# The latent attention's first sample is prepared inside the cross attention's last steps, and VectorE rotates its keys

**Profiler page.** How to read it: one execution, slowest core, us unless ns; L and a number is a source line. 1 busy time by engine, 2 the same in 40 slices (tenths; PEclk the granted TensorE clock), 3 DMA queues, 4 the chain that set the end, 5 groups by cost and what they waited for, 6 DMA issues and landing times. The chain is left out here.

```text
span 2416.0 us, 41818 instructions
## 1 busy us (share of the span) xinstructions
PE 2207.5 (91%) x17150; PEld 1806.7 (75%) x17150; DVE 1367.3 (57%) x2335; ACT 1007.9 (42%) x1781; POOL 866.0 (36%) x738
## 2 busy tenths in 40 slices
PE   5988898689889999999999999999699998789995
PEld 4666665344468889999999888998577776779994
DVE  7778876588863334433543344344444453677676
ACT  3786423377732323222322232222345543335552
POOL 3333332465522222222322222322454543025543
PEclk9999999899989999999999999999899998899998
DMA  6454102100021012110111121110000000247766
GB/s 244 161 174 133 49 1 106 53 1 1 1 79 70 36 36 70 70 36 30 68 70 36 36 94 36 36 36 1 27 2 2 2 2 2 101 162 279 287 232 234
DMA packets 45213, 186.89 MB, mean 77 GB/s; under 512 B 6753, under 2 KB 6753, under 8 KB 38625
## 3 DMA queue, kind: packets, MB, share of 16 engines
q1 hardware_dynamic: 37984, 161.16, 18.6%
q0 software_dynamic: 7040, 23.07, 2.8%
HBM read 153.80 MB, written 30.41 MB: 76 GB/s over the span
## 5 line engine op out<-in xcount | busy, mean ns | idle before, releaser
L247 POOL TENSOR_TENSOR c_prob<-c_prob,c_inv_mass 128x512 f32<-128x512 f32 x128 | 130.4, 1040 | 435.8 <-DVE c_inv_mass L239 435.8
L229 ACT ACTIVATE c_prob<-c_s_ps,c_neg_peak 128x256 f32<-128x256 f32 x256 | 118.0, 473 | 360.7 <-DVE c_neg_peak L218 360.7
L47 PE MATMUL c_ring<-c_xt_lo,bc_wq_hi 128*128 128x256 f32 x512 | 151.0, 295 | 5.4 <-POOL c_xt_lo L1657 5.4
L47 PE MATMUL c_ring<-c_ctx_lo,c_w_hi 128*128 128x256 f32 x512 | 145.9, 285 | 0.0
L48 PE MATMUL c_ring<-c_xt_hi,bc_wq_hi 128*128 128x256 f32 x512 | 145.1, 283 | 0.0
L49 PE MATMUL c_ring<-c_xt_hi,bc_wq_lo 128*128 128x256 f32 x512 | 144.9, 283 | 0.0
L48 PE MATMUL c_ring<-c_ctx_hi,c_w_hi 128*128 128x256 f32 x512 | 143.3, 280 | 0.0
L49 PE MATMUL c_ring<-c_ctx_hi,c_w_lo 128*128 128x256 f32 x512 | 143.1, 279 | 0.0
L1661 POOL TENSOR_TENSOR c_ctx_lo<-c_ctx_f,c_ctx_hi 128x1024 fp32r<-128x1024 f32 x32 | 78.4, 2449 | 167.2 <-ACT c_ctx_hi L1819 167.2
L525 POOL TENSOR_TENSOR a_fold<-a_prob 128x1024 f32<-128x1024 f32 x32 | 76.3, 2384 | 151.2 <-ACT a_prob L841 149.4
L203 PE MATMUL c_s_ps<-c_kt,c_qt 128*128 128x256 f32 x512 | 121.7, 381 | 4.0 <-ACT c_prob L229 4.0
(11 more groups left out here) (516 smaller groups left out, 7119.4 us busy)
## 6 DMA issues: line engine op xcount, KB each, us to landing
x_res<-b_w SPq DMA_DIRECT2D x48, 512.0 KB, 4.8
e_raw<-e_w SPq DMA_DIRECT2D x16, 1536.0 KB, 6.9
bc_raw<-c_w SPq DMA_DIRECT2D x16, 1024.0 KB, 6.0
c_ctx_f<-ctx_t SPq DMA_DIRECT2D x32, 512.0 KB, 3.5
c_xt_f<-xnt_scratch SPq DMA_DIRECT2D x24, 512.0 KB, 3.3
h_res<-e_w SPq DMA_DIRECT2D x8, 1536.0 KB, 7.1
wq_scratch<-x_res SPq DMA_DIRECT2D x24, 256.0 KB, 2.5
ab_wq<-wq_scratch SPq DMA_DIRECT2D x3, 2048.0 KB, 12.4
```

The lines of the kernel that those rows point to most:

```text
L47: pe.matmul(out, lhs[0], rhs[1], start=first, stop=False)
L229: ins = act.activation(self.prob[:, u % 2, j, 0:w], self.s_ps[:, j, 0:w], ACT.Exp, bias=self.neg_peak[:, u % 2, j:j + 1], scale=self.scale ...
L247: pool.tensor_tensor(part, part, self.inv_mass[:, u % 2, js].unsqueeze(2).to_broadcast([P, 2, w]), ALU.mult).then_inc(self.prob_done, 1)
```

**Old kernel.**

| what | before |
|---|---|
| median of the runs | 2423.63 us |
| the profiled execution's own time, its span | 2417.7 us, 2416.0 us |
| TensorE busy over the span | 2207.5 us (91%) |
| granted TensorE clock, mean | 0.962 |
| cross attention: first matmul of the last step's scores | 1686.37 us |
| cross attention: last matmul issued, last VectorE write of x ends | 1710.77, 1711.95 us |
| latent attention: first instructions of its block | 1712.86 us |
| GpSimd: one rotation of q or k (four instructions, L2110 to L2114) | 2.4 to 2.7 us |
| VectorE: sample 7's statistics and scales (L1493 to L1524) | 1726.77 to 1733.69 us |
| TensorE busy in 1713 to 1722, 1722 to 1728, 1741 to 1762 us | 2.40 of 9, 6.00 of 6, 16.33 of 21 us |
| granted clock in the same three stretches | 0.57, 0.79, 0.82 |
| TensorE busy in 1762 to 1798 us (a full turn) | 35.76 of 36 us |

**Task.**

```python
x = x + tanh(g_xattn[1]) * _L1_xattn_ref(_layernorm(x), ctx_2048, Wq, Wk, Wv, Wo)
# then, on y = _layernorm(x), per sample of 256 tokens:
def attention(x, kv_d_w, q_d_w, k_u_w, v_u_w, q_u_w, rope_k_w, rope_q_w, o_w):   # x = rmsnorm(y, ln1_w)
    kv_d, q_d = x @ kv_d_w, x @ q_d_w                      # latents, 128 wide
    k_p, q_p, v = kv_d @ k_u_w, q_d @ q_u_w, kv_d @ v_u_w
    k_r = apply_rope(x @ rope_k_w, cos, sin)               # keys' rotary part, from x itself
    q_r = apply_rope(q_d @ rope_q_w, cos, sin)
    ...  # 16 heads of 32, causal softmax, out @ o_w
h = y + attention(...)
out = h + moe(rmsnorm(h, ln2_w), ...)
```

**Change tried.** In the cross attention, sample 0's row scales are found in step 27, its rotary weights are loaded at step 28, its rows are normalised at the end of step 29 and scaled in step 30. In the last step TensorE turns the rows (`turn_rows`) between the two halves of the scores and makes the latents (`latents`) between the weighting and the output projection; ScalarE and VectorE split the results. The rotary weights are split there by ScalarE and GpSimd. The latent attention starts at turn -1 with the projections from the latents; VectorE rotates sample 0's keys, and GpSimd only its queries. The output weights are split by ScalarE at the end of turn -1, the statistics of sample 7 move from turn -1 to turn 0, and sample 1's inputs are turned after the first chunk of scores.

```diff
 cross_attention
+                if s == LATENT + 3:                                   # SP, step 28
+                    sp.wait_ge(latent_lo_done, 2)
+                    sp.dma_start(rope_raw, latent_w[:, sum(LATENT_PARTS):sum(LATENT_PARTS) + ROPE]).then_inc(rope_in, 16)
...
+            pool.wait_ge(rope_hi_done, 1)                             # GpSimd, after the last step
+            pool.tensor_tensor(handed.late_lo[:, 0:ROPE], rope_raw, f32(handed.late_hi[:, 0:ROPE]), ALU.subtract)
...
+            def turn_rows(t):
+                pe.wait_ge(scaled, 1)
+                def emit(bank):
+                    for c in range(C):
+                        mm = pe.transpose(bank[:, c * P:(c + 1) * P], rows[:, t, c * P:(c + 1) * P], ident[:, :])
+                    return mm
+                use(f"d{t}", LAST, emit)
+            def latents():
+                pe.wait_ge(latent_lo_done, 1)
+                await_free(pe, "d0", LAST)
+                await_free(pe, "d1", LAST)
+                def emit(bank):
+                    for n, w in enumerate((kv_d, q_d)):
+                        for c in range(C):
+                            mm = split_product(pe, bank[:, n * SEQ:(n + 1) * SEQ], (w[0][:, c, :], w[1][:, c, :]),
+                                               (xt_hi[:, c, :], xt_lo[:, c, :]), c == 0, c == C - 1)
+                    return mm
+                use("dl", LAST, emit)
...
                 if now:
                     scores(s, 0)
+                if s == LAST:
+                    turn_rows(0)
+                    turn_rows(1)
...
                 if nxt:
                     values(s + 1, 1)
+                if s == LAST:
+                    latents()
                 if now:
                     await_weights(s, WO)
...
+            def first_rows():                                         # ScalarE, end of step 29
+                act.wait_ge(scales_done, 1)
+                act.wait_ge(latent_lo_done, 2)
+                for t in range(TB):
+                    act.activation(rows[:, t, :], x_res[:, t, :], ACT.Identity, bias=handed.shift[:, t:t + 1],
+                                   scale=handed.row_rstd[:, 0, t:t + 1]).then_inc(rows_done, 1)
+            def turned_high():                                        # step 31, between the two exponentials
+                for t in range(TB):
+                    await_ready(act, f"d{t}", LAST)
+                    act.activation(xt_hi[:, :, t * P:(t + 1) * P], chunks(bank_of(f"d{t}", LAST)), ACT.Copy).then_inc(turned_hi_done, 1)
+            def rope_high():                                          # step 31, before output_high
+                act.wait_ge(rope_in, 16)
+                await_ready(act, "f1", LAST)
+                act.activation(handed.late_hi[:, 0:ROPE], rope_raw, ACT.Copy).then_inc(rope_hi_done, 1)
...
+            await_ready(act, "dl", LAST)
+            act.activation(handed.lat_hi[:, :, :].rearrange("p n q -> p (n q)"), bank_of("dl", LAST), ACT.Copy).then_inc(lat_hi_done, 1)
...
+                if s == LATENT + 2:                                   # VectorE, step 27
+                    dve.wait_ge(stats_done, TILES - TB)
+                    handed.find_row_scales(dve, chain, 0, TB).then_inc(scales_done, 1)
+                if s == LAST:
                     dve.wait_ge(stats_done, 2 * (TILES - TB) - TB)
-                    handed.find_row_scales(dve, chain, 0, TILES - TB)
+                    handed.find_row_scales(dve, chain, TB, TILES - TB)
...
 latent_attention
-        TURNS = range(-2, BATCH)
+        TURNS = range(-1, BATCH)
...
-            sp.dma_start(raw_of(ROPE), cols_of(ROPE)).then_inc(w_in[ROPE], 16)
             sp.dma_start(rope[:, :, :, :], rope_dram).then_inc(rope_in, 16)
...
-            inputs_low(0)
-            weights_low(ROPE)
...
-                if nxt:
+                if nxt and now:
                     rotate("k", i + 1, 0, kf, k_rotated)
...
                 if i == -1:
                     weights_low(OUT)
                     weights_low(REST)
                 if now:
                     cut(i, 3)
                     output_low(i, 0)
-                if i >= -1 and here(i + 2):
+                if here(i + 2):
                     inputs_low(i + 2)
...
                 if nxt:
                     if i == -1:
                         pe.wait_ge(mask_done, 1)
                     scores(i + 1, 0)
+                if i == -1:
+                    turn_inputs(1, 0)
+                    turn_inputs(1, 1)
...
-            normalise(0)
-            inputs(0, 0)
-            inputs(0, 1)
-            inputs_high(0)
-            weights_high(ROPE)
-            normalise(1)
 ScalarE's order in turn -1 is now: q0, q1, k0, k1 copied; normalise(1); value(0, 0); turned_high of qt and kt;
 inputs(1, 0); inputs(1, 1); inputs_high(1); normalise(0); normalise(2); value(0, 1); weights_high(OUT); weights_high(REST)
...
+            def rotate_first(t):                                      # VectorE
+                cos, sin = (rope[:, m, t, :].unsqueeze(1).to_broadcast([P, NH, RD]) for m in range(2))
+                x, part = kf[:, t, :, RD:], a[:, t, :].rearrange("p (m h r) -> p m h r", m=2, h=NH)
+                await_free(dve, f"k{t}", 0)
+                dve.tensor_tensor(part[:, 0], x, cos, ALU.mult)
+                dve.tensor_tensor(part[:, 1, :, 0:RD // 2], x[:, :, RD // 2:], sin[:, :, 0:RD // 2], ALU.mult)
+                dve.tensor_tensor(part[:, 1, :, RD // 2:], x[:, :, 0:RD // 2], sin[:, :, RD // 2:], ALU.mult).then_inc(first_products, 1)
+                dve.wait_ge(first_products, t + 1)
+                dve.tensor_tensor(x, part[:, 0], part[:, 1], ALU.add).then_inc(k_rotated, 1)
...
+                if after and now:
+                    scale_inputs(i + 2)
-                if i == -1:
+                if i == 0:
                     for n in range(FIRST, TILES):
                         handed.tile_stats(dve, x_res, n).then_inc(stats_done, 1)
                     dve.wait_ge(stats_done, TB)
                     handed.find_row_scales(dve, chain, FIRST, TILES).then_inc(scales_done, 1)
-                if i >= -1 and after:
-                    scale_inputs(i + 2)
...
+                if i == -1:                                           # after qt_lo and kt_lo of sample 0
+                    dve.wait_ge(k_rotated, TB)
+                    scale_inputs(1)
```

More of the change, by code:

```diff
@@ L1485, in __init__ @@
         self.wq_hi, self.wq_lo = sb("wq_hi", [P, C, D], F32R), sb("wq_lo", [P, C, D], F32R)
-        self.out_hi, self.out_lo = (w[:, :, :].rearrange("p c n -> p (c n)") for w in (self.wq_hi, self.wq_lo))
+        self.late_hi, self.late_lo = (w[:, :, :].rearrange("p c n -> p (c n)") for w in (self.wq_hi, self.wq_lo))
+        self.xt_hi, self.xt_lo = sb("xt_hi", [P, C, SEQ], F32R), sb("xt_lo", [P, C, SEQ], F32R)
+        self.lat_hi, self.lat_lo = sb("lat_hi", [P, 2, SEQ], F32R), sb("lat_lo", [P, 2, SEQ], F32R)
         self.row_var, self.row_rstd, self.row_tmp = (sb(n, [P, 2, TILES]) for n in ("row_var", "row_rstd", "row_tmp"))
@@ L1545, in cross_attention @@
     LATENT = STEPS - BATCH + 1
-    LAT = LATENT_PARTS[0]
+    LAST = STEPS - 1
+    LAT, ROPE = LATENT_PARTS[0], C * (D // 2)
     WQ, WK, WV, WO = range(4)
@@ L1566, in cross_attention @@
         next_raw = sb("next_raw", [P, sum(LATENT_PARTS)])
+        rope_raw, rows = next_raw[:, 0:ROPE], next_raw[:, ROPE:ROPE + TB * D].rearrange("p (t d) -> p t d", t=TB)
+        kv_d, q_d = ([w[:, n * C * P:(n + 1) * C * P].rearrange("p (c n) -> p c n", c=C) for w in (handed.latent_hi[0], handed.latent_lo[0])]
+                     for n in range(2))
         att = Attention(nc, ctx, "c", begun, ident, TB, SCALE, 1)
@@ L1572, in cross_attention @@
         xn_done, stats_done, chain_steps = sem("xn_done"), sem("stats_done"), sem("chain_steps")
-        latent_in, ln_in, latent_hi_done = sem("latent_in"), sem("ln_in"), sem("latent_hi_done")
+        latent_in, ln_in, rope_in, latent_hi_done, latent_lo_done, rope_hi_done = (
+            sem(n) for n in ("latent_in", "ln_in", "rope_in", "latent_hi_done", "latent_lo_done", "rope_hi_done"))
+        scales_done, rows_done, scaled, turned_hi_done, lat_hi_done = (
+            sem(n) for n in ("scales_done", "rows_done", "scaled", "turned_hi_done", "lat_hi_done"))
         block = ctx.enter_context(nc.Block())
@@ L1586, in cross_attention @@
         for s in TURNS:
-            for name, ahead in (("f0", 1), ("f1", 1), ("f2", 1), ("f3", 1), ("f4", 1), ("xt0", 2), ("xt1", 2), ("f5", 1), ("o0", 0), ("o1", 0)):
-                if turned(s + ahead) if name in ("xt0", "xt1") else here(s + ahead):
+            for name, ahead in (("f0", 1), ("f1", 1), ("f2", 1), ("f3", 1), ("f4", 1), ("xt0", 2), ("xt1", 2), ("f5", 1),
+                                ("d0", 0), ("d1", 0), ("dl", 0), ("o0", 0), ("o1", 0)):
```

(76 more changed lines are left out.)

52 lines of the change are left out of this document (27 added, 25 removed).

**After the run.** Change in run time: -0.46%.

The changed kernel takes 2412.85 us (median of five runs, 2410.98 to 2414.29) against 2424.23 us (2423.23 to 2424.56) for the kernel before: ratio 0.9954, 95% interval 0.9939 to 0.9968, some 11 us less. Beside the later experiments, on another chip, it took 2412.65 us against 2420.88: ratio 0.9959, 0.9945 to 0.9973. The profiled execution took 2410.98 us with a span of 2409.3 us; TensorE was busy for 2206.3 us of it, the mean granted clock was 0.964.

The account below looks back on a forecast made before the run. TensorE was taken to bound the kernel, short of work while the latent attention's pipeline fills. First scores 16 us earlier, less 3 waiting for inputs and 1 for statistics, gave 12 us: 2411.6 us, range 2407.5 to 2415.5.

Parts of the forecast that it names:

- The main cause: Latent block's start: sample 0's work up to its latents leaves the path; first projection at about 1713.4 us, not 1725.81.
- First scores: Latent attention's filling: first scores at 1724.8 us instead of 1740.79, 16 us earlier.
- Rotation split: Latent attention's filling: GpSimd rotates only the two queries, some 5 us instead of 10, while VectorE rotates the keys.
- The wait for sample 1's inputs behind the output weights: Before sample 1's latents: they wait some 3 us for GpSimd's low inputs, starting at 1742 us, 13 us earlier than before.
- the 14.4 us carried over from before: Latent attention's filling: the four chunks of scores take 14.4 us as before and end at 1739.2 us.
- Sample 7's statistics in turn 0: Turn 0 of the latent attention: 7 us of statistics on VectorE may hold up the first inverse, about 1 us.
- Cost of the moved work in the last cross step: Last cross step: latent matmuls fall into TensorE's 2.43 us wait, so the output projection starts some 0.4 us later.

**Why the prediction was right, and where its steps were off.**

The prediction was that preparing the latent attention's first sample in the cross attention's last steps would take the kernel to 2411.6 us, within 2407.5 to 2415.5. It takes 2412.85 us. **The main cause is the one forecast: the latent block starts at its projections, so TensorE no longer waits there for normalising, turning, splitting and latents.** From the block's start to its first projection 12.95 us became 0.60, and from the block's start to sample 0's output 79.7 became 69.1 us. With the preparation moved but GpSimd rotating the first keys as before, that stretch took 69.8 us, so the move alone holds 9.9 of its 10.6 us and VectorE's rotation 0.8. The timed kernel without that rotation took 2416.09 us, against 2420.88 for before and 2412.65 for the full change beside it; why the rotation is worth 3.4 us there and not 0.8 is not shown.

- **First scores forecast 11.9 us after the block's start (1724.8 less 1712.86): measured 13.4.** The forecast has no term for the clock. From 1718.3 to 1721.9 us the projections ran at a granted 0.53, behind an idle stretch of 2.35 us between the stages, and all 39 took 7.25 us against 5.67 at the full clock in the kernel before: 1.6 us, as much as was missed. The Trainium skill, "TensorE: Matmul & The Clock Gate", Part 1, says that the gate has two settings and follows how busy TensorE has been, and that where it switches varies from run to run. By that rule a gap at a stage's border can cost clock in the stage behind it; the trace agrees, with 1.00 ahead of 1718.3 us and 0.53 behind it.
- **Rotation split, "some 5 us instead of 10" of GpSimd's work taken off the path.** That length was right (a rotation took 2.4 us on GpSimd, first start to last end), its weight was not: ScalarE's copies and splits and the turning ran nearly as late. With GpSimd rotating the keys the scores came 1.6 us later, and 0.8 us were left at the end of turn 0. VectorE's two rotations took 1.83 and 1.28 us, measured likewise. The Trainium skill, "GPSIMD Engine Reference", section 4.1, puts two-input elementwise work at about twice VectorE's time on GpSimd; the trace agrees for the second rotation (2.4 against 1.28 us), less for the first (1.83 us).
- **The wait for sample 1's inputs behind the output weights, forecast 3 us: measured 2.26.** The mechanism was right. With the low inputs put ahead of the weights the wait vanished and the end of turn 0 came 2.9 us earlier, 0.4 us of it the clock (next item). The four chunks before it took longer than the 14.4 us carried over from before, 15.6 (1730.34 to 1745.96), with the last chunk at half clock.
- **Sample 7's statistics in turn 0, forecast 1 us: nothing that the traces show.** From sample 1's latents to sample 2's it is 40.45 us in the changed kernel and 40.00 before, but 40.04 with sample 1's low inputs put ahead and 40.01 with GpSimd rotating the keys, and both have the statistics in turn 0. The 0.45 us are clock: behind the 2.26 us wait sample 1's latents ran at the lower level until 1752.6 us, 4.4 us long, and 3.5 us long before.
- **Cost of the moved work in the last cross step, forecast 0.4 us: about 0.3 of the 1.0 us by which the step grew.** The start of the output projection, counted from the step's first scores, was 18.93 us before, 19.71 with only the operands' place changed, and 19.97 in the changed kernel. So 0.8 us came with the place and 0.3 with the inserted work. The 0.8 are an earlier fall of the clock, seen in all five traces with the new place and in neither trace of before; how the place brings it about is not shown.
- **What the prediction left out: where the operands lie.** It treated the move of the split inputs into memory shared by both stages as free. Every cross attention step became 0.08 us longer, 2.3 us over 30 steps; most of it, 0.07, lies in the 48 query matmuls of a step, which read their inputs from another place. The kernel before with that place alone changed took 2423.35 us against 2420.88 (ratio 1.0012, interval 1.0002 to 1.0022) and the same 945.3 us in those steps; a second trace of the kernel before gave 943.0 again.
- **The total fits better than its terms.** Forecast were 12 us; the traces from the cross attention on show 7.6 us less: 10.6 in the filling and turn 0, 2.4 in the last turn, less 2.3 and 1.0 in the cross attention and about 2 in the expert stage. The 2.4 and the 2 cancel, whatever ties them, so what is left is the filling less the cross attention: 10.6 less 3.3, or 7.3 us. The timed medians say 11.4 and 8.2, the ratios 11 and 10 with intervals that reach down to 7.8 and 6.5. Traced executions also differ by up to 5.8 us before the cross attention even starts. By the traces' 7.6 us the kernel would have come out near 2416, outside the range; that it was timed at 2412.85, so near the forecast, was partly luck.

What stays open: why this place is dearer for a matmul (another order of the tensors was not tried), why TensorE waits 2 us longer for an expert's split inputs in the changed kernel (4.7 to 5.3 us against 2.7 to 3.1), and what the timed gain has beyond the traces' 7.6 us.

**What to carry to other kernels.**

The filling of a software pipeline at a stage's border can be given to the last steps of the stage ahead, which have idle TensorE time and nothing of their own to fill it; the price is read from the last step, not from the work moved. Look through each engine's order for weights that nobody needs yet standing ahead of the input that the next turn waits for: that order was worth 2.9 us at the end of turn 0 here, though the timed medians (2411.14 against 2412.65 us) do not tell it apart. A tensor moved in on-chip memory is part of a change: measure the steps that read it by themselves, over many repeats, where 0.08 us a step becomes visible.

**What the runs showed of the hardware that was not expected.**

The same 48 matmuls (128x256, split float32) took 7.39 to 7.41 us with the scores ahead of them when their moving operand lay in the stage's own area (two traces), and 7.46 to 7.49 when it lay on the other side of on-chip memory (five traces, whose 30 steps agree to 0.02 us).

The drained last turn of the latent attention has several lengths for the same instructions, by the clock granted in it. Stretches of the changed kernel and of the one with the keys on GpSimd:

```profile
2016.40:2047.90 31.50, 24.23 (x327) 17.07 (x325) 8.80 (x10) 10.90 (x19) 7.45 (x10) 0.89 0.00 1
```

```profile
2018.60:2052.50 33.90, 26.73 (x327) 19.23 (x325) 8.76 (x11) 10.93 (x19) 7.45 (x10) 0.80 0.01 1
```

All engines but TensorE did the same in the same busy time; the clock was 0.89 in one and 0.80 in the other, and 2.4 us lie between them. In the short form it was at the lower level once, for about 7 us; in the long form for about 10 us and once more for about 3. Both traces of the changed kernel had the short form, both of before the long one, and so had the changed kernel with the keys on GpSimd and with the inputs' low part first, and the kernel with the place alone changed lay between (0.84, 32.9 us). So it is not less work that makes the short form; what decides is not shown. A change can win or lose such an amount in a stage where it did nothing.
